# Self-attention: query and key projected once in compact form, their high and low parts placed in the score rows by transfers through DRAM, scores in two banks

## The chip, the core and the metric

The kernel runs on one core of a Trainium2 chip (trn2). The metric is the device time of one execution in microseconds. One further execution was recorded by the hardware profiler; all rows below come from it.

## The reference, cut to what matters

One decoder layer over x of shape (64, 64, 128): self-attention, cross-attention over a context of the same shape, and a feed-forward layer of 8 experts of which each token takes 2. The change is in the first part alone:

```python
x = x + attn(layernorm(x), Wq, Wk, Wv, Wo)        # 16 heads of 8, 4 key/value heads
# inside attn, for each of the 64 batches of 64 tokens:
q = (x @ Wq).reshape(b, s, 16, 8);  k = (x @ Wk).reshape(b, s, 4, 8);  v likewise
scores = q @ k.T * 8 ** -0.5 + slopes[h] * (key_pos - query_pos)
out = softmax(scores) @ v;  return out @ Wo
```

Each key head serves four query heads. Query, key and score products run in the fp32r format, so each operand is split into a high part (rounded to fp32r) and a low part (the rest), and three products high x high, low x high, high x low are added.

## The kernel before

Four stages follow each other, with a barrier between them: self-attention, cross-attention and routing, experts, combination. `self_attention` takes the batches in 16 steps of 4 (STEP = 4, 256 tokens a step). Each engine has its own program, written by hand: a `body(s, par)` for each step, of four slots b = 0 to 3, one for each batch (n = 4s + b). Engines meet only at semaphores, and each engine's order is that of its code; `pipeline` runs the body for all steps, the middle ones in a loop unrolled by two. `par` is the half of a double buffer.

What a slot holds on each engine (names as in the code, the line that the profile gives behind them):

- **TensorE**: the transpose of the row maxima of the batch before (`ps_z`, L456); the score product of batch n (`ps_s`, one bank for all, L463), needed only for its row maxima; six projection matmuls for the next step (`ps_proj`, L475 to L477), in slots 0 and 1 for the query, in 2 and 3 for the key. In slot 1 the product of probabilities with values and with ones for the last step's four batches (`ps_pv`, L489) and the values of the next step (L501); in slot 2 the transpose of the normalised tokens `xn` of step s + 2 (L508); in slot 3 the output projection of step s - 2 (L517). Last in each slot the transposed score product of batch n - 1 (`ps_st`, L525), whose exp gives the probabilities.
- **VectorE**: the row maxima (L365), the low parts of query and key (L358), statistics of the tokens two steps ahead (L380, L374), their normalisation (L390), the low part of `xT` (L397), two reciprocals (L407) and the normalised output `att` (L411), the residual (L385).
- **ScalarE**: the exp of batch n - 2 (L274), the copy of the transposed maxima into the score rows of batch n - 1 (L280), the high parts (L265), `v_bd` (L294), `xT` and its high part (L298, L299).
- **POOL** (GpSimd): the variance's power -0.5 (L230, L232) and zeroing four rows of `q_st` (L243).
- **SP** (SyncE) only issues transfers: the loads at the start (L178 to L194), and in each step four writes of the attention output to a DRAM scratch (L202) and, once they have landed, one transfer back in another order (L205).

The tiles that matter are `q_st` and `k_st`, the operands of both score products. Their 128 rows hold for the query: rows 0 to 31 the high part, 32 to 63 the high part again, 64 to 95 the low part, 96 and up the maxima and the position term; for the key: high, low, high. So one matmul over all rows adds the three products. For TensorE to write them so, the weights `wq` and `wk` are laid out with their columns three times (and zeros where a key head meets rows of another): each head index h is a 128-column weight of its own, so query and key need 4 x 3 matmuls of 256 tokens each. ScalarE then copies rows 0 to 95 from PSUM (rounding them), and VectorE overwrites 32 of the rows with PSUM less the rounded value:

```python
dst = st[0:96, 1 - par, :, 2 * (b % 2):2 * (b % 2) + 2, :].rearrange("p b h q -> p h b q")
nc.scalar.copy(dst, ps_proj[b % 2][0:96, :].rearrange("p (h b q) -> p h b q", h=2, b=STEP))
```

## Time and profile before

| what | value |
|---|---|
| median of 3 runs (lowest, highest) | 811.45 us (808.33, 813.88) |
| the profiled execution, its own time | 811.86 us |
| its span, first to last instruction | 810.0 us |
| mean granted TensorE clock | 0.932 of full |
| TensorE busy over the span | 666.4 us (82%) |
| VectorE busy | 573.5 us (71%) |
| ScalarE busy | 449.7 us (56%) |
| self-attention, roughly | 0 to 230 us of the span |

The span lies inside the execution's time and leaves 1.86 us around it. In the rows, PE is TensorE, PEld its weight load, DVE VectorE, ACT ScalarE; SPq is SP issuing a transfer. "Clock" is the granted TensorE clock as a share of full speed. A name like `sa_ps_s` is the tile `ps_s` of the self-attention.

### The profile page before, as it was taken

The numbers are of one execution on the slowest core, as the hardware profiler recorded it, in microseconds if no ns is written. First come the engines' busy times: TensorE is split into PE (matmuls) and PEld (weight loads), VectorE is DVE, ScalarE is ACT, GpSimd is POOL, SyncE is SP. The second block draws the span as 40 slices with busy tenths as digits, with TensorE's granted clock in tenths as the row PEclk, the third lists the DMA queues.
The fourth block names the chain that finished last, engine by engine and source line by source line (L and its number), as shares of the span: only waits on it lengthen the run. The fifth ranks groups of instructions, "written<-read, shape, count | busy, mean of one in ns | idle before, by whom it ended". The sixth has DMA issues, their size and how long they took to land. (4 is left out here: it accounts for less than half of the span.)

```text
span 810.0 us, 25063 instructions
## 1 busy us (share of the span) xinstructions
PE 666.4 (82%) x8867; PEld 588.9 (73%) x8867; DVE 573.5 (71%) x1642; ACT 449.7 (56%) x990; POOL 261.6 (32%) x354
## 2 busy tenths in 40 slices
PE   3788888888649999999999999999661499999930
PEld 2666666667438888888888888888550499999930
DVE  4677877876555777888888888977744367777715
ACT  3465655655326766666666666666420377777720
POOL 3122122122021112333333333332224057777640
PEclk9799999999859999999999999999985599999975
DMA  8101001001124000000000000000004122222109
GB/s 269 36 15 28 20 19 26 19 19 27 29 68 206 9 9 16 21 18 20 20 20 20 20 20 20 13 14 15 16 14 86 47 72 75 72 73 70 53 8 311
DMA packets 45433, 39.11 MB, mean 48 GB/s; under 512 B 14768, under 2 KB 41009, under 8 KB 45120
## 3 DMA queue, kind: packets, MB, share of 16 engines
q1 hardware_dynamic: 34704, 26.86, 11.6%
q0 software_dynamic: 4544, 8.47, 3.4%
q10 hardware_dynamic: 6128, 3.02, 1.4%
q8 instruction: 35, 0.57, 0.3%
q14 instruction: 22, 0.18, 0.1%
HBM read 24.48 MB, written 14.76 MB: 48 GB/s over the span
## 5 line engine op out<-in xcount | busy, mean ns | idle before, releaser
L1132 POOL DMA_INDIRECT results_by_token<-ex_y,ex_dest x78 | 79.8, 1023 | 25.3 <-issue 22.9
L1243 PE MATMUL ex_o<-ex_w_now,ex_hT 128*128 128x128 f32 x624 | 75.7, 275 | 0.0
L791 DVE TENSOR_REDUCE ca_neg_max<-ca_st 128x8 f32<-128x512 f32 x64 | 43.3, 677 | 44.3 <-PE ca_st L1007 26.1
L1243 PEld LDWEIGHTS ex_o<-ex_w_now,ex_hT 128*128 128x128 f32 x624 | 72.9, 192 | 0.0
L676 POOL DMA_INDIRECT rows_by_expert<-ro_rows,ro_place_u x64 | 63.6, 994 | 22.6 <-issue 22.3
L365 DVE TENSOR_REDUCE sa_z<-sa_ps_s 128x8 f32<-128x512 f32 x64 | 43.3, 676 | 38.9 <-PE sa_ps_s L463 37.9
L1045 PE MATMUL ca_m<-ca_wo,ca_oT 128*128 128x128 f32 x512 | 65.4, 283 | 2.3 <-DVE ro_logits L879 2.3
L1232 PE MATMUL ex_h<-ex_xT_hi,ex_w_now 128*128 128x256 f32 x312 | 63.2, 300 | 1.7 <-DVE ex_xT_lo L1204 1.7
L1156 ACT ACTIVATE ex_hT<-ex_h,ex_b_now 128x256 f32<-128x256 f32 x156 | 61.7, 473 | 5.0 <-PE ex_h L1232 4.5
L1045 PEld LDWEIGHTS ca_m<-ca_wo,ca_oT 128*128 128x128 f32 x512 | 62.4, 198 | 2.5 <-issue 2.5
L720 ACT COPY ca_q<-ca_p 128x512 f32<-128x512 f32 x64 | 37.6, 588 | 47.0 <-PE ca_p L946 46.9
L742 ACT COPY ca_v<-ca_p 128x512 f32<-128x512 f32 x64 | 37.4, 584 | 39.6 <-PE ca_p L955 39.3
L274 ACT ACTIVATE sa_probs<-sa_ps_st 128x512 f32<-128x512 f32 x64 | 38.5, 602 | 25.3 <-PE sa_ps_st L525 24.3
L1232 PEld LDWEIGHTS ex_h<-ex_xT_hi,ex_w_now 128*128 128x128 f32 x312 | 50.1, 199 | 2.0 <-DVE ex_w_now L1201 2.0
L778 DVE TENSOR_REDUCE ca_sums<-ca_raised 128x8 f32<-128x512 f32 x64 | 43.5, 680 | 10.3 <-ACT ca_raised L736 9.7
L711 ACT COPY ca_oT<-ca_o 128x512 f32<-128x512 f32 x64 | 34.4, 589 | 29.4 <-PE ca_o L987 28.8
L976 PE MATMUL ca_pt<-ident,ca_probs 128*128 128x128 f32 x256 | 41.2, 275 | 10.2 <-DVE ro_place L855 6.6
L783 DVE TENSOR_TENSOR ca_probs<-ca_raised,ca_recip 128x512 f32<-128x512 f32 x64 | 45.8, 715 | 2.9
L230 POOL TENSOR_TENSOR sa_var_eps<-sa_mean_var,sa_eps 128x2 f32<-128x2 f32 x16 | 3.1, 194 | 138.4 <-DVE sa_mean_var L374 129.9
L976 PEld LDWEIGHTS ca_pt<-ident,ca_probs 128*128 128x128 f32 x256 | 31.3, 140 | 20.5 <-DVE ro_place L855 7.4
L794 DVE TENSOR_TENSOR ca_low<-ca_st,ca_neg_max 128x512 f32<-128x512 f32 x64 | 44.3, 691 | 2.2
L1232 PE MATMUL ex_h<-ex_xT_lo,ex_w_now 128*128 128x256 f32 x156 | 45.1, 289 | 0.0
(198 smaller groups left out, 2022.9 us busy)
## 6 DMA issues: line engine op xcount, KB each, us to landing
ex_rows<-rows_by_expert SPq DMA_DIRECT2D x39, 130.0 KB, 2.2
w<-in_ff_w SPq DMA_DIRECT2D x2, 2048.0 KB, 9.9
co_both<-results_by_token SPq DMA_DIRECT2D x8, 512.0 KB, 8.1
ca_keys<-in_ctxT SPq DMA_DIRECT2D x16, 128.0 KB, 2.1
out_x<-x_sb ACTq DMA_DIRECT2D x8, 256.0 KB, 6.2
results_by_token<-ex_y,ex_dest POOLq DMA_INDIRECT x78
sa_scratch_even<-sa_att SPq DMA_DIRECT2D x32, 32.0 KB, 1.6
sa_attT<-sa_scratch_even SPq DMA_DIRECT2D x8, 128.0 KB, 2.1
```

Source lines behind the costliest of these rows:

```text
L365: nc.vector.tensor_reduce(z[:, b % 2, :, MAX_ROW:MAX_ROW + G1], ps_s[:, :].rearrange("p (a g k) -> p a g k", a=2, g=G1), axis=AX.X, op=ALU ...
L676: nc.gpsimd.indirect_dma_start(rows_dram, at, out_rows[:, 1 - par, t, k, :], None)\
L778: nc.vector.tensor_reduce(sums[:, :], raised[:, old, :, :], axis=AX.X, op=ALU.add).then_inc(S["summed"], 1)
L783: tt(probs[:, old, :, :], raised[:, old, :, :], recip[:, :].unsqueeze(2).broadcast_to([P, HALF, SEQ]), ALU.mult)\
L791: nc.vector.tensor_reduce(neg_max[:, u % 2, :], scores, axis=AX.X, op=ALU.max, negate=True)\
L794: tt(low[:, u % 2, :, :], scores, neg_max[:, u % 2, :].unsqueeze(2).broadcast_to([P, HALF, SEQ]), ALU.add)\
L976: ins = nc.tensor.transpose(ps_pt[:, a * P:(a + 1) * P], probs[:, r, 2 * a:2 * a + 2, :].rearrange("p b k -> p (b k)"), ident[:, :])
L1045: ins = nc.tensor.matmul(ps_m[:, 0:P], oT[:, t, c // 2, c % 2, :, :].rearrange("p b q -> p (b q)"), wo[:, c, :], start=(c == 0), stop=(c = ...
L1132: nc.gpsimd.indirect_dma_start(result_dram, at, y[:, q, h, :], None, bounds_check=TOPK * BATCH * SEQ - 1, oob_is_err=False)\
L1156: nc.scalar.activation(hT[:, par, c, :], ps_h[c][:, 0:ROWS], ACT.Gelu_apprx_tanh, bias=b1_now[:, par, c:c + 1]).then_inc(S["gelu"], 1)
L1232: ins = nc.tensor.matmul(ps_h[c][:, 0:ROWS], left, right[:, par, :], start=left is hi and right is xT_hi, stop=right is xT_lo)
L1243: ins = nc.tensor.matmul(ps_o[q][:, h * P:(h + 1) * P], hT[:, q, c, h * P:(h + 1) * P], w2_now[:, (slot - 1) % SLOTS, c, :], start=(c == 0 ...
```

## The change

Query and key are projected once, without repetition: `wq_full` holds the 4 x 32 query columns, `wk_full` the 32 key columns four times over. Six matmuls a step, all in slot 0 and for step s + 2, write `ps_proj`, one bank, query in its first half and key in its second. In slot 1 ScalarE rounds them into `q_parts` and `k_parts` (its copy fills both places of the high part), and VectorE writes the low part beside them. From there SP writes eight transfers a step into DRAM scratches laid out row by row (`q_dram`, `k_dram`), and a step later two transfers read rows 0 to 95 of `q_st` and `k_st` from them. The zeros of the key scratch are written once, ahead of the first step. So the front of the pipeline is one step longer (bodies begin at s = -3, and statistics, normalisation and `xT` are for step s + 3).

The freed bank becomes the second score bank. A slot's score product stands ahead of the transpose of the maxima and waits for the maximum of two batches before. The values product writes only the 32 columns that are read.

Cut from the diff: the splitting of the compact weights at the start (L326 to L330 before), the shift of statistics, normalisation and `xT` by one step on all engines, and the weights of the cross-attention, which are now turned in the two score banks instead of the two projection banks.

```diff
-    wq_hi, wq_lo = f32r("sa_wq_hi", HG, P), f32r("sa_wq_lo", HG, P)
-    wk_hi, wk_lo = f32r("sa_wk_hi", G1, P), f32r("sa_wk_lo", G1, P)
+    wq_full, wk_full = f32("sa_wq_full", HG, 32), f32("sa_wk_full", 4, G1, HD1)
+    wq_hi, wq_lo = f32r("sa_wq_hi", P), f32r("sa_wq_lo", P)
+    wk_hi, wk_lo = f32r("sa_wk_hi", P), f32r("sa_wk_lo", P)
...
+    q_parts, k_parts = f32r("sa_q_parts", 2, 3, TOK), f32r("sa_k_parts", 2, 3, TOK)
...
-    ps_proj = [pb("ps_proj0"), pb("ps_proj1")]
-    ps_s, ps_z, ps_st = pb("ps_s"), pb("ps_z"), pb("ps_st")
+    ps_proj = pb("ps_proj")
+    ps_s = [pb("ps_s0"), pb("ps_s1")]
+    ps_z, ps_st = pb("ps_z"), pb("ps_st")
...
+    q_dram = nc.dram_tensor("sa_q_scratch", (2, 32, 3, STEP, HG, SEQ), FP32).ap()
+    k_dram = nc.dram_tensor("sa_k_scratch", (2, 32, 3, STEP, G1, SEQ), FP32).ap()
...
+            sp.wait_ge(s_zero, 4)
+            sp.dma_start(k_dram.rearrange("x r a b g k -> (r a) x (b g k)"), zeros[0:MAX_ROW, :].unsqueeze(1).broadcast_to([MAX_ROW, 2, G1 * TOK]))\
+              .then_inc(s_kzero, 16)
+            sp.wait_ge(s_kzero, 16)
+
             def body(s, par):
 
+                if live(s + 1, STEPS):
+
+                    wait(sp, s_ST, STEP * s)
+                    wait(sp, s_written[1 - par], written(s + 1, 1 - par))
+                    for st, dram in ((q_st, q_dram), (k_st, k_dram)):
+                        sp.dma_start(st[0:MAX_ROW, 1 - par, :, :, :].rearrange("r b h q -> r (b h q)").bitcast(FP32),
+                                     dram[1 - par, :, :, :, :, :].rearrange("r a b h q -> (r a) (b h q)"))\
+                          .then_inc(s_placed[1 - par], 16)
+                if live(s + 2, STEPS):
+
+                    wait(sp, s_lo, 2 * (s + 3))
+                    if live(s, STEPS):
+                        wait(sp, s_placed[par], placed(s, par))
+                    for n, (parts, dram, size) in enumerate(((q_parts, q_dram, 32), (k_parts, k_dram, HD1))):
+                        for h in range(HG):
+                            rows = slice(size * h, size * h + size)
+                            to = dram[par, :, :, :, h, :].rearrange("r a b t -> r (a b) t")
+                            sp.dma_start(to[rows, :, :] if n else to,
+                                         parts[rows, par, :, :].rearrange("r a (b t) -> r (a b) t", b=STEP).bitcast(FP32))\
+                              .then_inc(s_written[par], 16)
                 if live(s - 1, STEPS):
                     wait(sp, s_att, s)
 
...
+            pipeline(sp, -2, STEPS + 1, body)
...
-            def high_part(s, par, b):
-
-                wait(act, s_proj, STEP * (s + 1) + b + 1)
-                if b == 0:
-                    wait(act, s_ST, STEP * s)
-                st = (q_st, k_st)[b // 2]
-                dst = st[0:96, 1 - par, :, 2 * (b % 2):2 * (b % 2) + 2, :].rearrange("p b h q -> p h b q")
-                nc.scalar.copy(dst, ps_proj[b % 2][0:96, :].rearrange("p (h b q) -> p h b q", h=2, b=STEP))\
+            def high_parts(s, par):
+
+                wait(act, s_proj, s + 3)
+                if live(s, STEPS):
+                    wait(act, s_written[par], written(s, par))
+                nc.scalar.copy(q_parts[:, par, 0:2, :], ps_proj[:, 0:TOK].unsqueeze(1).broadcast_to([P, 2, TOK])).then_inc(s_hi, 1)
+                nc.scalar.copy(k_parts[0:32, par, 0:3:2, :], ps_proj[0:32, TOK:2 * TOK].unsqueeze(1).broadcast_to([32, 2, TOK]))\
...
                                    ps_z[MAX_ROW:P, 0:256]).then_inc(s_rows, 1)
-                if live(s + 1, STEPS):
-                    for unit in ((), (0, 1), (2,), (3,))[b]:
-                        high_part(s, par, unit)
+                if b == 1 and live(s + 2, STEPS):
+                    high_parts(s, par)
...
+                if b == 1 and live(s + 3, STEPS):
+                    dve.wait_ge(s_stats, s + 4)
+                def low_parts():
+
+                    for m, (parts, rows) in enumerate(((q_parts, P), (k_parts, 32))):
+                        wait(dve, s_hi, 2 * (s + 3))
+                        nc.vector.tensor_tensor(parts[0:rows, par, 2 - m, :], ps_proj[0:rows, TOK * m:TOK * m + TOK],
+                                                parts[0:rows, par, 0, :].bitcast(FP32), ALU.subtract).then_inc(s_lo, 1)
...
-                if b == 1 and live(s + 1, STEPS):
-                    low_part(0)
+                if b == 1 and live(s + 3, STEPS):
+                    for t in range(TPS):
+                        ins = nc.vector.bn_aggr(mean_var[:, 1 - par, t, :], stats[:, 1 - par, t, :])
+                    ins.then_inc(s_aggr, 1)
                 if b == 1 and live(s + 2, STEPS):
-                    for t in range(TPS):
-                        ins = nc.vector.bn_aggr(mean_var[:, par, t, :], stats[:, par, t, :])
-                    ins.then_inc(s_aggr, 1)
...
+                if live(n, BATCH):
+
+                    wait(pe, s_placed[par], placed(s, par))
+                    wait(pe, s_reset, s - 1)
+                    wait(pe, s_max, n - 1)
+                    for a in range(2):
+                        ins = nc.tensor.matmul(ps_s[b % 2][:, a * 256:(a + 1) * 256],
+                                               q_st[:, par, b, 2 * a:2 * a + 2, :].rearrange("p h q -> p (h q)"),
+                                               k_st[:, par, b, :, :].rearrange("p g k -> p (g k)"), start=True, stop=True)
+                    ins.then_inc(s_S, 1)
                 if live(n - 1, BATCH):
 
                     wait(pe, s_max, n)
                     for a in range(2):
                         ins = nc.tensor.transpose(ps_z[:, a * P:(a + 1) * P], z[:, (b - 1) % 2, a, :], ident[:, :])
                     ins.then_inc(s_Z, 1)
...
+                if b == 0 and live(s + 2, STEPS):
+
+                    wait(pe, s_xTlo, s + 3)
+                    wait(pe, s_lo, 2 * (s + 2))
+                    for hi, lo, out in ((wq_hi, wq_lo, ps_proj[:, 0:TOK]), (wk_hi, wk_lo, ps_proj[:, TOK:2 * TOK])):
+                        nc.tensor.matmul(out, hi[:, :], xT_hi[:, par, :], start=True, stop=False)
+                        nc.tensor.matmul(out, lo[:, :], xT_hi[:, par, :], start=False, stop=False)
+                        ins = nc.tensor.matmul(out, hi[:, :], xT_lo[:, par, :], start=False, stop=True)
                     ins.then_inc(s_proj, 1)
...
-                            ins = nc.tensor.matmul(ps_t[64 * g2:64 * g2 + 64, m * P:(m + 1) * P],
-                                                   xT[:, 1 - par, m * SEQ:(m + 1) * SEQ], wv[:, :], start=True, stop=True)
+                            ins = nc.tensor.matmul(ps_t[64 * g2:64 * g2 + 64, m * P:m * P + 32],
+                                                   xT[:, 1 - par, m * SEQ:(m + 1) * SEQ], wv[:, 0:32], start=True, stop=True)
```

Two places in the order of the program, first TensorE in slot 0 of a middle step. Before: the transpose of the maxima, the scores, six query projections, the transposed scores.

```order
L456 MATMUL sa_ps_z<-ident,sa_z 128x128 x2
L463 MATMUL sa_ps_s<-sa_k_st,sa_q_st 128x256 x2
L475 MATMUL sa_ps_proj<-sa_xT_hi,sa_wq_hi 128x256
L476 MATMUL sa_ps_proj<-sa_xT_hi,sa_wq_lo 128x256
L477 MATMUL sa_ps_proj<-sa_xT_lo,sa_wq_hi 128x256
L475 MATMUL sa_ps_proj<-sa_xT_hi,sa_wq_hi 128x256
L476 MATMUL sa_ps_proj<-sa_xT_hi,sa_wq_lo 128x256
L477 MATMUL sa_ps_proj<-sa_xT_lo,sa_wq_hi 128x256
L525 MATMUL sa_ps_st<-sa_q_st,sa_k_st 128x256 x2
```

The same slot now (with the scores of the next slot behind it):

```order
L494 MATMUL sa_ps_s<-sa_k_st,sa_q_st 128x256 x2
L502 MATMUL sa_ps_z<-ident,sa_z 128x128 x2
L52 REGISTER_ALU
L509 MATMUL sa_ps_proj<-sa_xT_hi,sa_wq_hi 128x256
L510 MATMUL sa_ps_proj<-sa_xT_hi,sa_wq_lo 128x256
L511 MATMUL sa_ps_proj<-sa_xT_lo,sa_wq_hi 128x256
L509 MATMUL sa_ps_proj<-sa_xT_hi,sa_wk_hi 128x256
L510 MATMUL sa_ps_proj<-sa_xT_hi,sa_wk_lo 128x256
L511 MATMUL sa_ps_proj<-sa_xT_lo,sa_wk_hi 128x256
L561 MATMUL sa_ps_st<-sa_q_st,sa_k_st 128x256 x2
L494 MATMUL sa_ps_s<-sa_k_st,sa_q_st 128x256 x2
```

The scores moved ahead of the transpose, and the six projections of this slot are the whole step's; slots 1 to 3 have none.

Second, SP in two middle steps of before (the waits that stand in front of a transfer are in brackets, by the names of their semaphores: `sa_normalised` is counted by VectorE's `att`, `sa_att_out` by the landing of the writes):

```order
L202 DMA sa_scratch_odd<-sa_att 32x4x64 [waits sa_normalised]
L202 DMA sa_scratch_odd<-sa_att 32x4x64 x3
L52 ISA
L205 DMA sa_attT<-sa_scratch_odd 128x256 [waits sa_att_out_odd]
L52 REGISTER_ALU
L202 DMA sa_scratch_even<-sa_att 32x4x64 [waits sa_normalised]
L202 DMA sa_scratch_even<-sa_att 32x4x64 x3
L52 ISA
L205 DMA sa_attT<-sa_scratch_even 128x256 [waits sa_att_out_even]
```

One middle step of SP now (`sa_scoresT` is counted by TensorE's transposed scores, `sa_qk_lo_done` by VectorE's low parts, `sa_qk_parts_written` and `sa_qk_placed` by landed transfers):

```order
L52 ISA [waits sa_scoresT]
L219 DMA sa_q_st<-sa_q_scratch 96x1024 [waits sa_qk_parts_written_odd]
L219 DMA sa_k_st<-sa_k_scratch 96x1024
L52 ISA
L52 ISA [waits sa_qk_lo_done]
L231 DMA sa_q_scratch<-sa_q_parts 384x1x64 [waits sa_qk_placed_even]
L231 DMA sa_q_scratch<-sa_q_parts 384x1x64 x3
L231 DMA sa_k_scratch<-sa_k_parts 96x1x64 x4
L238 DMA sa_scratch_odd<-sa_att 32x4x64 [waits sa_normalised]
L238 DMA sa_scratch_odd<-sa_att 32x4x64 x3
L52 ISA
L241 DMA sa_attT<-sa_scratch_odd 128x256 [waits sa_att_out_odd]
```

Ten transfers and three kinds of waits were put ahead of the attention output of each step, in the same queue.

## Rows read from the trace of the kernel before

**Rows 1.** Windows, ten middle steps: length, busy time by engine, granted clock, DMA share, GB/s.
```profile
61.90:183.20 121.30, 101.88 (x1021) 82.50 (x1020) 96.38 (x191) 71.09 (x160) 27.79 (x30) 1.00 0.09 22
```

**Rows 2.** Groups by line, same stretch: busy us, mean ns; idle before.
```profile
L358 DVE TENSOR_TENSOR sa_q_st<-sa_ps_proj,sa_q_st 32x512 fp32r<-32x512 f32 x20 | 13.8, 689 | 0.8
L265 ACT CAST sa_q_st<-sa_ps_proj 96x512 fp32r<-96x512 f32 x20 | 11.4, 582 | 0.2
```

**Rows 3.** Timeline of one step: start us, length us, engine, line, idle before.
```profile
133.19 0.50 PE L463 MATMUL sa_ps_s<-sa_k_st,sa_q_st 128*128 128x256 f32 x2 [0.60 <-DVE sa_k_st L358]
...
134.12 0.28 PE L477 MATMUL sa_ps_proj<-sa_xT_lo,sa_wq_hi 128*128 128x256 f32 x1
...
136.56 1.07 PE L489 MATMUL sa_ps_pv<-sa_probs,sa_v_bd 128*32 128x256 f32 x16
...
138.42 1.09 PE L501 MATMUL sa_ps_t<-sa_wv,sa_xT 128*64 128x128 f32 x16
...
139.44 0.51 PE L525 MATMUL sa_ps_st<-sa_q_st,sa_k_st 128*128 128x256 f32 x2
...
139.92 0.48 PE L463 MATMUL sa_ps_s<-sa_k_st,sa_q_st 128*128 128x256 f32 x2
...
140.44 0.69 DVE L365 TENSOR_REDUCE sa_z<-sa_ps_s 128x8 f32<-128x512 f32 x1 [2.01 <-PE sa_ps_s L463]
...
141.91 0.43 PE L508 MATMUL sa_ps_t<-ident,sa_xn 128*128 128x128 f32 x2 [0.78 <-DVE sa_xn L390]
...
142.38 0.37 ACT L298 COPY sa_xT<-sa_ps_t 128x256 f32<-128x256 f32 x1 [0.64 <-PE sa_ps_t L508]
```

**Rows 4.** Timeline of the last step, without projections.
```profile
213.12 0.50 PE L525 MATMUL sa_ps_st<-sa_q_st,sa_k_st 128*128 128x256 f32 x2 [0.61 <-ACT sa_q_st L280]
...
213.66 0.60 ACT L274 ACTIVATE sa_probs<-sa_ps_st 128x512 f32<-128x512 f32 x1 [0.59 <-PE sa_ps_st L525]
...
214.28 0.36 ACT L280 CAST sa_q_st<-sa_ps_z 32x256 fp32r<-32x256 f32 x1
...
214.70 0.51 PE L525 MATMUL sa_ps_st<-sa_q_st,sa_k_st 128*128 128x256 f32 x2 [0.17 <-ACT sa_q_st L280]
```

**Rows 5.** Timeline of SP in the step of rows 3.
```profile
134.61 1.73 SPq L202 DMA_DIRECT2D sa_scratch_odd<-sa_att  x4
...
137.55 0.34 SPq L205 DMA_DIRECT2D sa_attT<-sa_scratch_odd  x1
```

**Rows 6.** DMA view: packets from 16 to 20 us; issues: KB each, us to landing.
```profile
DMA packets 519, 1.63 MB, mean 408 GB/s; under 512 B 60, under 2 KB 60, under 8 KB 519
...
rt_pad<-in_ff_pad SPq DMA_DIRECT2D x1, 130.0 KB, 5.6
...
sa_attT<-sa_scratch_even SPq DMA_DIRECT2D x8, 128.0 KB, 2.1
```

**Rows 7.** DMA view, 134.5 to 137.5 us: packets, queue (share of 16 engines), landing.
```profile
DMA packets 576, 0.13 MB, mean 44 GB/s; under 512 B 576, under 2 KB 576, under 8 KB 576
...
q1 hardware_dynamic: 576, 0.13, 20.7%
...
sa_scratch_odd<-sa_att SPq DMA_DIRECT2D x4, 32.0 KB, 1.6
```

**Rows 8.** Timeline: SP's last load, first score products of first and last step.
```profile
18.97 0.43 SPq L194 DMA_DIRECT2D rt_pad<-in_ff_pad  x1
...
25.68 0.77 PE L463 MATMUL sa_ps_s<-sa_k_st,sa_q_st 128*128 128x256 f32 x2 [1.48 <-DVE sa_k_st L358]
...
205.39 0.50 PE L463 MATMUL sa_ps_s<-sa_k_st,sa_q_st 128*128 128x256 f32 x2 [0.28 <-DVE sa_k_st L358]
```

**Rows 9.** Windows of the last step, columns as in rows 1.
```profile
204.00:208.00 4.00, 1.78 (x11) 1.21 (x10) 3.62 (x7) 1.64 (x4) 0.00 (x0) 1.00 0.04 8
...
209.00:210.00 1.00, 1.00 (x16) 0.54 (x12) 0.00 (x0) 0.00 (x0) 0.00 (x0) 0.50 0.15 33
...
212.00:217.00 5.00, 3.14 (x21) 2.30 (x19) 3.87 (x6) 3.06 (x7) 0.00 (x0) 1.00 0.01 2
```

More of the change, by code:

```diff
@@ L238, in body @@
                     wait(pool, s_ST, STEP * s)
-                    if live(s + 2, STEPS):
-                        wait(pool, s_rstd, s + 3)
+                    if live(s + 3, STEPS):
+                        wait(pool, s_rstd, s + 4)
                     wait(pool, s_reset, s - 1)
@@ L294, in slot @@
                         nc.scalar.copy(dst[:, :, :, HD1 * g2:HD1 * g2 + HD1], src).then_inc(s_vbd, 1)
-                if b == 2 and live(s + 2, STEPS):
-                    wait(act, s_T, s + 3)
-                    nc.scalar.copy(xT[:, par, :], ps_t[:, 0:TOK]).then_inc(s_xTf, 1)
-                    nc.scalar.copy(xT_hi[:, par, :], ps_t[:, 0:TOK]).then_inc(s_xThi, 1)
+                if b == 2 and live(s + 3, STEPS):
+                    wait(act, s_T, s + 4)
+                    nc.scalar.copy(xT[:, 1 - par, :], ps_t[:, 0:TOK]).then_inc(s_xTf, 1)
+                    nc.scalar.copy(xT_hi[:, 1 - par, :], ps_t[:, 0:TOK]).then_inc(s_xThi, 1)
             def body(s, par):
@@ L416, in body @@
                     slot(s, par, b)
-                    if isinstance(s, int) and s == -2 and b == 1:
+                    if isinstance(s, int) and s == -3 and b == 1:
                         split_weights()
@@ L437, in fold_weights @@
                     for j in range(4):
-                        ins = nc.tensor.transpose(ps_proj[c % 2][:, j * P:(j + 1) * P], src[:, 4 * (c % 2) + j, :], ident[:, :])
+                        ins = nc.tensor.transpose(ps_s[c % 2][:, j * P:(j + 1) * P], src[:, 4 * (c % 2) + j, :], ident[:, :])
                     ins.then_inc(s_turned, 1)
@@ L443, in slot @@
             def slot(s, par, b):
-                if isinstance(s, int) and s == -1 and b == 0:
-                    pe.wait_ge(s_split, 6)
+                if isinstance(s, int) and s == -2 and b == 0:
+                    pe.wait_ge(s_split, 9)
                 if isinstance(s, int) and s == 0 and b == 0:
@@ L513, in slot @@
                     wait(pe, s_res, s - 2)
-                    wait(pe, s_xTf, cap(s + 3, STEPS))
-                    wait(pe, s_xThi, cap(s + 3, STEPS))
+                    wait(pe, s_xTf, cap(s + 4, STEPS))
+                    wait(pe, s_xThi, cap(s + 4, STEPS))
                     for t in range(TPS):
```

115 lines of the change are left out of this document (50 added, 65 removed).

## The prediction

> **What bounds the kernel now.** I read four views, in this order. First the windows, to find the stage and see whether an engine is full: over the middle of the self-attention the granted clock is 1.00, TensorE is busy 101.9 of 121.3 us and VectorE 96.4, so none is full [rows 1]. The low part of the query runs 20 times there, twice a step, so the stretch holds ten steps of 12.13 us [rows 1, 2]. Second the timeline of one step, to see who waits for whom. The first score product of a step waits 0.60 us for the low part of the keys, the last thing VectorE does to the rows that it reads; and the transpose of the normalised tokens waits 0.78 us for VectorE, which could take them up only behind a maximum [rows 3]. Third the timeline of the last step, in which nothing is projected any more: a slot there lasts 1.58 us, from one transposed-score product to the next: 0.54 us to its exp, 0.60 exp, 0.36 for the row of maxima, 0.08 between [rows 4]. So the floor of a slot is a ping-pong between TensorE and ScalarE, and a step of 12.13 us is far above four of them, because projections, high parts and low parts lie in each slot of three engines. Fourth the DMA queues: they are nearly idle in mid-stage (a share of 0.09) [rows 1]. The change trades work of the engines in each slot for transfers, so what counts is the new period of a step, the new start, and whether the transfers stay inside the period.
>
> **The period, part by part.** *Projections*: 24 matmuls a step become 6, all in slot 0, so 18 go. Between 133.19 and 134.12 start two score products and six projections, 0.12 us a matmul, so 18 x 0.12 = 2.1 us of TensorE. The 6 that stay take 0.7 us, behind scores and transpose (0.5 us): 1.2, inside the 1.58 us in which slot 0 waits for ScalarE anyway. Cost nothing; if that cover were gone, 0.7 us.
> *High parts*: four ScalarE copies of 0.58 us become two over as many columns, one from 256 columns read twice: 2.3 to 1.2 us. *Low parts*: four VectorE subtractions of 0.69 us become two over half the columns: between 0.35 and 0.69 each, I take 0.45, so 0.9 instead of 2.8 us. VectorE falls from 9.6 to 7.7 us a step [rows 1, 2]. Neither bounds the period then.
> *Values product*: 16 matmul records from 138.42 to 139.44, 1.02 us [rows 3], now over 32 instead of 128 columns. The trace has no such form. Ends: 1.02 (the weight load alone sets it) and 0.26 (columns alone). I take 0.6.
> *Two score banks, scores ahead of the transpose*: the next score product no longer waits for the last maximum, nor for low parts of its own step.
> The longest chain of a new step, from one transposed-score product (ST) to the next:
> Slot 1: exp of the ST before it (0.54 + 0.60 + 0.06 = 1.20), the probabilities-by-values products 136.56 to 138.42 = 1.86, values 0.60: 3.66.
> Slot 2: ST 0.24; score to its maximum 0.52 (139.92 to 140.44), maximum 0.69, then the normalised tokens up to their transpose 0.78 (141.13 to 141.91), the transpose 0.20: 2.43.
> Slot 3: ScalarE takes xT 0.47 us after the transpose (141.91 to 142.38), two copies of 0.37 to 0.38, then exp 0.60 and the row of maxima 0.36 with 0.10 of gaps: 2.28 after the transpose, 2.08 after the ST.
> Slot 0: 1.58.
> Sum 9.75 us against 12.13 [rows 1, 3, 4]. With values at 0.26 it is 9.4, at 1.02 it is 10.2. If VectorE came free earlier in slot 2, that slot could shrink towards 1.6, which gives 8.9 as the lowest end.
>
> **The transfers in a period.** SP gets eight writes and two placings a step ahead of its five old ones; the placing waits for the transposed scores of slot 0, and it stands behind the old wait for the attention output. Take the first score product of a step as zero. The attention output is issued 1.42 later (133.19 to 134.61), the transfer back at 137.55, done issuing at 4.70 [rows 3, 5]. The next placing is issued then, and the first score product of the next step waits for it. Its length: the transfer back of 128 KB lands 2.1 us after issue; the placing brings 786 KB, 655 more, at the 408 GB/s of the start 1.6 us, at half that 3.2 [rows 6]. So it lands at 4.8 + 3.7 = 8.5 (10.1 at half rate), against a period of 9.75: hidden with 1.2 us to spare. The writes follow; four of the old ones take SP 1.73 us and gaps of 0.05, so eight take 3.7 us of issue [rows 5], done by about 9, ahead of the next attention output at 9.75 + 1.4. POOL's row reset and the new ScalarE wait for the writes of two steps ago end long before.
> Queue time: 1,920 packets of 256 B in writes, 512 old ones, 16 engines: 152 each. The four old writes of just this form took 20.7% of 16 engines in 3 us for 576 packets, 17 ns each [rows 7]: 2.6 us. With 1.9 for the placing and about 0.5 for the transfer back that is 5 us an engine in 9.75. The other end for a packet is 123 ns (519 packets of 3 KB on average filled 16 engines for 4 us) [rows 6]; I take 17, which is of the same form and size.
> The Trainium skill (DMA: Bandwidth & Descriptors, Specifications) speaks against the change here: transfers below 512 B per descriptor do a read-modify-write and miss line rate. The trace has 256 B packets at 17 ns, 15 GB/s an engine, so it shows no such loss at low load; were each twice as long, the sum would be 7.6 us an engine, still inside. The same page (Why a DMA increments its semaphore by 16) lets a DMA use the largest number up to 16 that divides both outer sizes, so the key writes from 8 partitions would use 8 engines; no run here shows it yet, and those eight would carry 176 packets instead of 152.
>
> **The start.** Before, the first score product is at 25.68. Now SP, behind its last load (issued 18.97, landing 5.6 later at 24.6), zeroes the key scratch with 786 KB, at 408 GB/s landed at 26.6, and waits for it. Then eight writes (3.7, the last lands 1.6 after its issue at 30.0) to 31.7, the placing 3.9 to 35.6. So the first score product comes at 35.7, 10.0 later [rows 6 to 8]. Ends: 32 (zeroing hidden) and 40 (half rate). What hid the start before, weight splitting and the loads, is done by then; TensorE idles longer. The second step's parts are placed by 43, in time for a start at about 45.
>
> **The sum.** Before, the first score product of the last step is at 205.39: 179.7 us for 15 periods, 2.2 less than 15 x 12.13, since the first and last steps lack work [rows 8]. I keep the 2.2. New: 35.7 + 15 x 9.75 - 2.2 = 179.8, so 25.6 us earlier. What comes after (last step, weights of the cross-attention, later stages) is unchanged. From the profiled execution's own 811.86 us (span 810.0) that is 786.2; its distance to the median of the runs, 811.45, is 0.4, so I say 786.5. In general: time = 811.86 + 10.0 - 15 x (12.13 - period); it breaks even at a period of 11.46. A measurement of this kernel can tell about 1%, some 8 us.
>
> **Rivals.**
> *A, the round trip becomes the period.* The attention output, the transfer back and the placing stand in one row on SP; the period is 4.8 us plus the landing. For it: the slack is only 1.2 us, and placing, writes and attention output share one queue. Against it: the queue is empty now. If the placing takes 5.1 to 6.6 us, the period is 9.9 to 11.4 and the time 788 to 811; at the middle, 10.7, 800.
> *B, slower: TensorE's clock falls.* TensorE loses 2.5 us of work a step and stands in slots 2 and 3 at about half busy. For it: between 204 and 208 it was busy 1.78 of 4 us, and at 209 the granted clock was 0.50. Against it: from 212 to 217, busy 3.14 of 5 us, it stayed at 1.00 [rows 9]. At 0.50 in slot 1 alone the chain grows by 1.86 + 0.6 to 12.2, the time to 823. It turns slower when the low clock covers 70% of slot 1 (1.7 of 2.46 us).
> *C, slower: the queues fill.* From 60 ns a packet (152 x 60 + 2.4 = 11.5) the engines of the DMA bound the period; at 123 it is 21 us and the time 950. Against it: 17 ns in the only row of this form.
>
> **How the numbers follow.** The forecast 0.66, its own range 774 (period 9.2, start 32) to 797 (period 10.3, start 38); A 0.16; B 0.11; C 0.07. Faster by over 1% (below 803.7): 0.66 and 0.10 of A, 0.76. Slower (above 820): most of B and C, 0.13. Within 1%: the rest of A and partial B or C, 0.11. The range for 8 in 10 is 774 to 811: it leaves out little of the forecast below, and B and C above.
>
> **What would show it.** Right: issues of the attention output 9.5 to 10.2 us apart; the first score product near 35.7; no wait of the first score product for the placed rows; a DMA share near 0.5; granted clock 1.00. Wrong: that score product waiting for the placing DMA (A), 0.50 in the windows (B), a DMA share over 0.9 (C), a values product that still takes 1 us, or a start past 40.

## The result, and the profile of the changed kernel

The changed kernel takes 804.34 us (median of 20 runs, 800.51 to 808.84), the kernel before 809.43 beside it (20 runs, 806.6 to 813.88): a ratio of 0.994, 95% interval 0.9922 to 0.9957. It is faster, by 5 us (0.6%, the interval leaves out 1) where 25 were forecast. The profiled execution took 805.75 us, its span 803.9, against 811.86 and 810.0.

I read the result from the end of the stage back. First score products of the first and last step, timeline of TensorE:

```profile
38.19 0.77 PE L494 MATMUL sa_ps_s<-sa_k_st,sa_q_st 128*128 128x256 f32 x2 [12.15 <-DMA sa_k_st<-sa_k_scratch]
...
202.50 0.80 PE L494 MATMUL sa_ps_s<-sa_k_st,sa_q_st 128*128 128x256 f32 x2 [2.72 <-DMA sa_k_st<-sa_k_scratch]
```

Before they stood at 25.68 and 205.39 [rows 8]. So the start is 12.5 us later and the fifteen periods take 164.3 us instead of 179.7, 10.95 a step; the last step begins 2.9 us earlier. (The attention outputs show the same: 71.37 to 192.36 in eleven steps, 11.0, and 10.65 in five steps in a row.) The stage is what limits the gain, and both rows already name the wait: placed rows. A step on SP, by its timeline (start, length of the issue):

```profile
126.89 1.88 SPq L238 DMA_DIRECT2D sa_scratch_even<-sa_att  x4
129.98 0.34 SPq L241 DMA_DIRECT2D sa_attT<-sa_scratch_even  x1
130.81 0.32 SPq L219 DMA_DIRECT2D sa_q_st<-sa_q_scratch  x1
131.16 0.43 SPq L219 DMA_DIRECT2D sa_k_st<-sa_k_scratch  x1
131.80 2.82 SPq L231 DMA_DIRECT2D sa_q_scratch<-sa_q_parts  x4
134.66 2.83 SPq L231 DMA_DIRECT2D sa_k_scratch<-sa_k_parts  x4
137.53 1.88 SPq L238 DMA_DIRECT2D sa_scratch_odd<-sa_att  x4
140.62 0.34 SPq L241 DMA_DIRECT2D sa_attT<-sa_scratch_odd  x1
141.18 0.32 SPq L219 DMA_DIRECT2D sa_q_st<-sa_q_scratch  x1
```

From 131.80 to 139.41 there is no gap above 0.04 us: writes and output are issued back to back, and what stands between is the 1.2 us that SP waits for its own output before it sends it back. SP's program is a closed ring of 10.65 us: each step of it begins as soon as the last one ends. That the output waits not for VectorE, but for SP, is in the timeline of all engines around it:

```profile
134.66 2.83 SPq L231 DMA_DIRECT2D sa_k_scratch<-sa_k_parts  x4
134.74 0.42 DVE L447 TENSOR_TENSOR sa_att<-sa_ps_pv,sa_recip 128x256 f32<-128x256 f32 x1
135.86 0.30 PEld L494 LDWEIGHTS sa_ps_s<-sa_k_st,sa_q_st 128*128 128x128 f32 x2 [1.64 <-issue]
135.87 0.57 PE L494 MATMUL sa_ps_s<-sa_k_st,sa_q_st 128*128 128x256 f32 x2 [1.44 <-DMA sa_k_st<-sa_k_scratch]
```

The output is ready at 135.16 and issued at 137.53, behind eight writes; so it is in each of the eleven steps (the next: ready at 147.22, issued at 148.15). The placing issued at 130.81 has landed at 135.87, and TensorE stood idle for it, as it did in nine steps between 60 and 180 us, 12.7 us in all. Windows of the two halves of that step (columns as in [rows 1]), and issues of the middle stretch with KB and us from issue to landing:

```profile
130.80:135.80 5.00, 2.33 (x14) 1.72 (x14) 4.18 (x8) 2.71 (x7) 0.15 (x1) 1.00 0.90 239
135.80:141.20 5.40, 5.33 (x48) 4.09 (x48) 2.52 (x8) 2.38 (x5) 1.03 (x3) 0.68 0.33 64
```

```profile
q1 hardware_dynamic: 31593, 16.72, 57.6%
...
sa_q_st<-sa_q_scratch SPq DMA_DIRECT2D x11, 384.0 KB, 3.8
sa_k_st<-sa_k_scratch SPq DMA_DIRECT2D x11, 384.0 KB, 4.6
```

The engines of the DMA are full only while placing and writes run together, and the clock, 1.00 before, falls in the half that follows TensorE's wait. The last placing has no writes of query and key behind it, only the four of an output:

```profile
197.26 0.47 SPq L219 DMA_DIRECT2D sa_q_st<-sa_q_scratch  x1
...
200.00:201.00 1.00, 0.00 (x0) 0.00 (x0) 0.00 (x0) 0.41 (x1) 0.00 (x0) 1.00 1.05 299
```

The score product that waits for it stands at 202.50, 5.2 us after that issue, and its `k_st` half lands 4.7 us after its own, against a median of 4.6 with the writes. So with the writes gone the placing takes as long, and it keeps the engines of the DMA full. The values product, which the trace of before did not have in this form, ran from 141.29 to the transposed scores at 141.88.

### The profile page after: what moved, and what is told of

Read it like the earlier page. It is cut to its first block and busy times, and to the rows that moved or that the text cites. A ratio compares the mean times of both kernels' runs of the same rounds, so it can differ in the third digit from the quotient of the medians.

```text
span 803.9 us, 24509 instructions
## 1 busy us (share of the span) xinstructions
PE 635.8 (79%) x8579; PEld 553.6 (69%) x8579; DVE 533.4 (66%) x1613; ACT 429.5 (53%) x958; POOL 258.3 (32%) x354
## 5 line engine op out<-in xcount | busy, mean ns | idle before, releaser
L494 PE MATMUL sa_ps_s<-sa_k_st,sa_q_st 128*128 128x256 f32 x128 | 30.3, 322 | 28.3 <-DMA sa_k_st<-sa_k_scratch 28.1
L814 DVE TENSOR_REDUCE ca_sums<-ca_raised 128x8 f32<-128x512 f32 x64 | 43.5, 679 | 10.5 <-ACT ca_raised L772 9.9
L1023 PE MATMUL ca_o<-ca_pT,ca_v 64*64 64x64 f32 x2048 | 44.8, 226 | 0.0
```

What stands on the lines that cost most here:

```text
L814: nc.vector.tensor_reduce(sums[:, :], raised[:, old, :, :], axis=AX.X, op=ALU.add).then_inc(S["summed"], 1)
L1023: ins = nc.tensor.matmul(ps_o[b][64 * h1:64 * h1 + 64, (2 * a + old) * SEQ:(2 * a + old + 1) * SEQ], v_all[keys_of, owner, tile, HD2 * h:H ...
```

## The experiments

Each ratio is against the kernel before, run beside the experiment; its median was between 805.97 and 811.0 us, so ratios compare closely and microseconds only roughly. Three theories were told apart. **I**: SP's serial program is the period. **Q**: the queues' packets and the way through DRAM are. **C**: the granted clock is.

**1. The order of one instruction.** The transfer back waits for the output of the same step; here it is issued a body later, behind the placing, where the output has long landed.

```diff
+                if live(s - 2, STEPS):
+                    wait(sp, s_out[par], STEP * moved(s - 2, par))
+                    sp.dma_start(attT[:, par, :], by_head[par]).then_inc(s_move[par], 16)
                 if live(s + 2, STEPS):
...
-                    wait(sp, s_out[1 - par], STEP * moved(s - 1, 1 - par))
-                    sp.dma_start(attT[:, 1 - par, :], by_head[1 - par]).then_inc(s_move[1 - par], 16)
```

> In SP's body the transfer back of the attention output (with its wait for the landed writes) moves behind the next placing; every transfer stays. Theory I (SP's serial program is the period: 0.9 placing, 5.7 eight writes, 1.9 attention output, 1.2 wait for its landing, 0.3 transfer back, about 0.5 between, 10.6 us): 1.2 + 0.3 leave the path from output to placing, SP's chain is then 9.2 us and the chain of the engines of 9.8 us takes over; about 15 x 0.9 us less, 788 to 794 us. Theory Q (the DMA queues are full behind the placing, which lands 5 us after its issue): the same packets, period stays 10.6 to 11, 802 to 806 us. Theory C (the clock at half in places stretches the steps): 802 to 806 us.

Measured: 788.5 us, 0.976 of before (0.9723 to 0.9797). SP's timeline:

```profile
130.09 0.32 SPq L219 DMA_DIRECT2D sa_q_st<-sa_q_scratch  x1
130.45 0.42 SPq L219 DMA_DIRECT2D sa_k_st<-sa_k_scratch  x1
131.07 0.34 SPq L224 DMA_DIRECT2D sa_attT<-sa_scratch_odd  x1
131.75 2.63 SPq L234 DMA_DIRECT2D sa_q_scratch<-sa_q_parts  x4
134.43 2.83 SPq L234 DMA_DIRECT2D sa_k_scratch<-sa_k_parts  x4
137.35 1.83 SPq L241 DMA_DIRECT2D sa_scratch_even<-sa_att  x4
139.67 0.32 SPq L219 DMA_DIRECT2D sa_q_st<-sa_q_scratch  x1
```

From placing to placing it is 9.58 us here; over eleven steps (69.55 to 175.91) the mean is 9.67. From the output at 128.01 on, four outputs in a row are issued 0.03 us after VectorE has them ready (137.32 for the one at 137.35), SP having done its last key write 0.07 to 0.13 us before: SP's program and the engines' chain are now of one length. Same bytes, same packets, and the mean DMA share rose to 0.65 to 0.68: against Q. The clock came back to 1.00 from 80 to 180 us with no more work for TensorE, so its dips were a consequence of the wait: against C as a cause. The move has a price: behind the placing the transfer back lands 4.4 us after its issue (median) instead of 2.1, and TensorE waits for it 8.8 us between 60 and 180 us, where it now waits for placed rows not at all.

**2. Four writes more.** Each query write cut in two, the same bytes and packets.

```diff
                         for h in range(HG):
+                            for part in (slice(0, 3),) if n else (slice(0, 2), slice(2, 3)):
```

> Each of the four query writes of a step is cut into two transfers, parts 0 and 1 and part 2; the same bytes and data packets, four more issues on SP a step. Theory I: 4 x 0.67 = 2.7 us more a step, 14 steps, about 842 us (836 to 846), with attention outputs 13.3 us apart. Theory Q: packets unchanged, 804 to 808 us. Theory C: unchanged, 802 to 808 us.

Measured: 818.39 us in the one run, outputs 11.83 us apart (73.70 to 203.80) against 11.0.

```profile
126.66 3.79 SPq L232 DMA_DIRECT2D sa_q_scratch<-sa_q_parts  x8
130.50 2.82 SPq L232 DMA_DIRECT2D sa_k_scratch<-sa_k_parts  x4
```

The eight query writes take SP 3.82 us on average, where four took 2.99 in the changed kernel, and the step grows by the same 0.8. Bytes do not move it, issue time does. My number was off: I expected 2.7 us more a step and 842 us, because I priced half a write like a whole one.

**3. No transfers after the first two steps.** The writes and placings are left out from step 2 on, so that score rows keep the old tokens' parts, the output differs from the reference and the tokens go to other experts; its total says nothing, only the stage is read.

```diff
-                if live(s + 1, STEPS):
+                if isinstance(s, int) and 0 <= s + 1 < 2:
...
-                if live(s + 2, STEPS):
+                if isinstance(s, int) and 0 <= s + 2 < 2:
```

> Writes and placings of query and key are left out from step 2 on, so the score rows keep steps 0 and 1; the engines do all their work. It measures the chain of the engines alone. Theories I and Q: the forecast's chain holds, period 9.75 us (9.4 to 10.2), first scores of the last step at 38.2 + 144 = 182 us, time 783 to 788 us. Theory C (clock, not transfers): the period stays above 10.5 us and the time near 804 us.

Measured: outputs 9.34 us apart (69.38 to 172.12), clock 1.00 from 80 us on. That is the engines' own chain, forecast as 9.75; without the last of the eleven, 8.41 us, it is 9.43.

**4. One score bank.** The score product goes back behind the transpose, into one bank.

```diff
+                    wait(pe, s_max, n)
                     for a in range(2):
-                        ins = nc.tensor.matmul(ps_s[b % 2][:, a * 256:(a + 1) * 256],
+                        ins = nc.tensor.matmul(ps_s[0][:, a * 256:(a + 1) * 256],
```

> Undo one part: one score bank and the transpose of the maxima ahead of the scores again; all else as in the changed kernel. Theory I: the slots have slack that SP's chain of 10.6 us hides, so within 3 us of the changed kernel, 802 to 808 us. Rival (the second bank is what gains): the one wait for the last maximum costs about 0.3 us in a slot, 15 x 1.2 = 18 us, 820 us.

Measured: 802.12 us, 0.9944 (0.9921 to 0.9967), outputs 10.95 us apart (69.10 to 189.59): the same as the changed kernel. While SP is the period, the second bank brings nothing; what it brings beside a shorter ring wasn't tried.

**5. Which forms cost SP how much.** Seven forms behind the last step, each issued into an empty queue, all twice (the second turn within 0.02 us of the first).

```diff
+                sp.dma_start(forms[0:32, :, 0, :], cut(0, 32)).then_inc(s_forms, 16)
+                sp.wait_ge(s_forms, 16 * (count + 1))
...
```

> The changed kernel with fourteen DMAs more on SP behind its last step, each one waited for before the next is issued, so that nothing stands in its queue: seven forms, each twice. 32 partitions x 12 x 64 floats (a query write), 8 x 12 x 64 (a key write), 16 x 12 x 64, 32 x 4 x 64, 32 x 768 in one piece a partition, 8 x 768, 128 x 768. If the issue time belongs to the form: the query write takes 0.6 us and the key write 0.65 again, and the whole ones 0.4. If it is the queue that holds SP back in the step (full of the packets of the writes ahead): both take 0.45 us or less here. Only the issue times are read; the time of the kernel is that of the changed one and some 40 us.

```profile
223.75 0.60 SPq L253 DMA_DIRECT2D sa_forms<-sa_q_parts  x1
226.14 0.69 SPq L255 DMA_DIRECT2D sa_forms<-sa_q_parts  x1
228.52 0.58 SPq L257 DMA_DIRECT2D sa_forms<-sa_q_parts  x1
230.91 0.32 SPq L259 DMA_DIRECT2D sa_forms<-sa_q_parts  x1
232.44 0.32 SPq L261 DMA_DIRECT2D sa_whole<-sa_q_parts  x1
234.21 0.29 SPq L263 DMA_DIRECT2D sa_whole<-sa_q_parts  x1
235.82 0.35 SPq L265 DMA_DIRECT2D sa_whole<-sa_q_parts  x1
```

In the order of the expectation: the query write 0.60, the key write 0.69, 16 partitions 0.58, the query write's first third (4 pieces a partition) 0.32, then whole rows of 32, 8 and 128 partitions 0.29 to 0.35. So 0.6 to 0.7 belongs to the form: twelve pieces a partition cost 0.3 us more than four or one, and fewer partitions don't make it cheaper. In the steps, where the queue is in use, a query write takes 0.75 on average (2.99 for four) and a key write 0.71 (2.83 for four), so some 0.1 us of the query's is not of the form.

**6, 7, 8. One write for the queries and one for the keys**, in place of four each (7 with the transfer back moved too, 8 with the key write first).

```diff
-                        for h in range(HG):
...
+                    row, part = 3 * TOK * HG, STEP * HG * SEQ
+                    q_to = q_dram[par, :, :, :, :, :].rearrange("r a b h t -> h r (a b) t")
+                    k_to = bass.AP(k_dram.tensor, par * 32 * row, [[HD1 * row + SEQ, G1], [row, HD1], [part // STEP, 3 * STEP], [1, SEQ]])
```

> The changed kernel with one write of all four heads for the queries and one for the keys in place of four each: the same bytes, the same 1,920 pieces of 256 bytes, two instructions on SP in place of eight. Theory I: SP's program of 10.65 us loses 5.65 and gains two issues of at most 1.6 us each, and at 6.4 to 8.2 us is no longer the bound; the engines' chain of 9.44 us is, with what waits for placed rows are left: 785 to 793 us. Theory Q (the queues' packets and the way through DRAM bound the period): the packets are the same, 800 to 806 us. Rival: one issue of 1,536 pieces costs SP four times that of 384 (2.6 and 2.8 us): 804 us, no change.

> One write for the queries and one for the keys, and the transfer back behind the next placing. Theory I: SP's program is 5 to 7 us, the period is the engines' chain, 9.44 us against the 9.44 to 9.76 of the version with the transfer moved alone: 783 to 788.5 us, and TensorE waits for placed rows hardly at all. Theory Q: the placed rows are what PE waits for, in about the same amount as with eight writes: 788 us or more and a wait for placed rows in each step. If merging costs SP as much as eight issues: 788.5 us, the same as the moved transfer alone.

> The kernel with one write for the queries and one for the keys (836.4 us, where the query write took SP 0.55 us and the key write behind it 6.0 to 6.6), with the key write issued first. If SP is held by the transfers that stand before an instruction (the way out of the 1,536 pieces of the query write: 5.5 us at 72 GB/s): the key write takes 0.7 us or less, the query write 0.55, and the first attention output behind them is held instead, 3.5 us or more; the time stays within 8 us of 836. If the issue time belongs to the form of the key write (its heads lie along a diagonal): it takes 6 us again and the query write 0.55.

Measured: 836.41 us, 1.0349 (1.0315 to 1.0383); with the transfer moved 820.73, 1.0158 (1.0139 to 1.0178); with the keys first 833.02 in one run. All my numbers for 6 and 7 were wrong in sign. SP in 6:

```profile
139.13 0.43 SPq L219 DMA_DIRECT2D sa_k_st<-sa_k_scratch  x1
139.83 0.54 SPq L231 DMA_DIRECT2D sa_q_scratch<-sa_q_parts  x1
140.43 6.26 SPq L231 DMA_DIRECT2D sa_k_scratch<-sa_k_parts  x1
146.73 2.71 SPq L237 DMA_DIRECT2D sa_scratch_even<-sa_att  x4
```

and in 8:

```profile
150.46 0.65 SPq L231 DMA_DIRECT2D sa_k_scratch<-sa_k_parts  x1
151.16 1.48 SPq L231 DMA_DIRECT2D sa_q_scratch<-sa_q_parts  x1
154.08 6.05 SPq L237 DMA_DIRECT2D sa_scratch_odd<-sa_att  x4
```

The long issue is always behind the large query write, whatever stands there: keys 6.3 in the one, outputs 6.05 for four instead of 1.88 in the other. So SP is held by the transfers ahead of it, and not by the form of the key write, as 8 was to tell. One number of 8 was missed: the query write itself took 1.48 here, behind the merged key write, where 0.55 was expected. Why they leave so slowly, in two windows of 6:

```profile
154.00:155.00 1.00, 0.68 (x4) 0.30 (x2) 1.00 (x2) 0.41 (x2) 0.00 (x0) 1.00 1.02 266
...
157.00:158.00 1.00, 1.00 (x11) 1.00 (x9) 0.94 (x3) 0.37 (x1) 0.00 (x0) 1.00 0.32 72
```

While the query write drains, the DMA share is flat at 0.32 and the rate 72 GB/s, against 266 at a full share: the write does not fill the 16 engines, and a share of 0.32 is the time of 5.1 of them. 1,536 pieces of 256 bytes at 72 GB/s are 5.5 us, what SP stands still. The Trainium skill (DMA: Bandwidth & Descriptors, Why a DMA increments its semaphore by 16) has a rule for the number: a DMA takes the largest number of engines up to 16 that divides the outermost size on both sides. My merged write has 128 partitions on one side and 4 heads outermost on the other, so 4 engines by that rule. The trace is near it and does not show it: four full engines would be a share of 0.25, no view here counts engines, and the view itself runs a little over 1.00 when all are full. No merged write with another outermost size was tried, so that few engines, and not the 1,536 pieces in one instruction, make it slow stays an argument. The bytes were the same, and the kernel was 3.5% slower than before.

**9. Tokens ahead of the maximum**, on top of 1: in slot 2 VectorE normalises first.

```diff
+                if b == 2 and live(s + 3, STEPS):
+                    wait(dve, s_rstd, s + 4)
...
                 maxima()
```

> The version with the transfer back behind the next placing (788.5 us, attention outputs 9.44 to 9.76 us apart), and in slot 2 VectorE normalises the next tokens ahead of the maximum. There TensorE waits for the normalised tokens, 11.8 us in the stretch 60:180. Theory I (SP's program is the bound as soon as it is longer than the engines' chain): that program now costs 10.65 less the 1.2 us wait for the attention output, 9.4 us, so a chain shortened by some 0.5 us a step gives 0 to 0.1 us a step: 785 to 789 us. Rival, the engines' chain of 9.44 us is what bounds it: 0.55 us a step for 15 steps goes, 779 to 782 us. If the maximum's delay is on the chain itself: 790 us or more.

Measured: 787.96 us, 0.975 (0.973 to 0.9771): no change against 1, in theory I's range. The wait for `xn` fell from 11.8 to 6.9 us in 60:180, but the outputs were no closer (68.20 to 178.14, 10.0 us each, most of them 9.4 and 10.5 in turn). So the time is in the range and the reason is not the one I gave: in the long steps around 93, 113 and 133 us SP stands 1.4 to 1.5 us between its transfer back and its writes, till the low parts are there.

```profile
113.94 0.40 DVE L397 TENSOR_TENSOR sa_k_parts<-sa_ps_proj,sa_k_parts 32x256 fp32r<-32x256 f32 x1
...
114.37 2.60 SPq L234 DMA_DIRECT2D sa_q_scratch<-sa_q_parts  x4
```

In this step TensorE had before waited 1.11 us for the transfer back (at 107.54) and was then granted 0.50 from 108 to 110 us. Five of the six windows of 20 us between 60 and 180 us are at 0.90 or 0.91 here, against 0.97 to 1.00 in 1.

**10. The start.** On top of 9, the zeroing of the keys' scratch goes ahead of the rest of the input, and the fifteen loads for later stages are issued on SP at the end of steps 0 and 1.

```diff
+                if isinstance(s, int) and s in (0, 1):
+                    for dst, src in later_loads[0:3] if s == 0 else later_loads[3:]:
+                        sp.dma_start(dst, src).then_inc(s_later, 16)
```

> The version with the transfer back behind the placing and the tokens ahead of the maximum (788.0 us), and the start changed: the zeroing of the keys' scratch goes ahead of the rest of the input, and the fifteen loads for later stages are issued in SP's steps 0 and 1 behind the attention output. The first score product, at 38.2 us in the changed kernel, waited for placed rows 12 us there. Theory: the first writes come 6 to 10 us earlier, the first score product stands at 28 to 32 us, and of that 2 to 5 us are given back as fifteen issues of 0.3 to 0.7 us delay SP in two steps: 780 to 785 us. Rival, the loads in SP's program delay placed rows by as much as the start gains: 786 to 790 us.

Measured: 787.87 us, 0.9758 (0.9712 to 0.9804). The rival was right:

```profile
28.30 0.76 PE L496 MATMUL sa_ps_s<-sa_k_st,sa_q_st 128*128 128x256 f32 x2 [2.71 <-DMA sa_k_st<-sa_k_scratch]
```

The first score product came 9.6 us earlier than in 9 (37.91), the second attention output 2.0 earlier (66.18 against 68.20): twelve loads in one step had cost SP 6.3 us. The start was late through the order on SP, and what is taken off SP at one place was paid at another.

**11. The key writes on POOL**, on top of 9. POOL waits in a one-column addition ahead of the four DMAs.

```diff
-                    for n, (parts, dram, size) in enumerate(((q_parts, q_dram, 32), (k_parts, k_dram, HD1))):
...
+                    nc.gpsimd.tensor_tensor(past_wait[:, :], zeros[:, 0:1], zeros[:, 0:1], ALU.add).then_inc(s_past, 1)
+                    for h in range(HG):
+                        rows = slice(HD1 * h, HD1 * h + HD1)
+                        pool.dma_start(k_dram[par, rows, :, :, h, :].rearrange("r a b t -> r (a b) t"),
```

> The same 788.0 us version with the four key writes issued by POOL, which is busy 5.6 of 20 us, in place of SP. Theory I: SP's program loses 2.83 us and is 6.6 us; the outputs, 9.4 and 10.4 us apart in turn there, come at the engines' chain, 9.0 to 9.4 us: 778 to 784 us. Rival 1, the engines' chain alone makes the 9.8: 788 us, no change. Rival 2, POOL takes over 1 us an issue and the keys are placed late, TensorE waiting for them in each step: over 792 us.

Measured: 781.92 us, 0.9678 (0.9631 to 0.9725). POOL and SP:

```profile
139.21 2.36 POOL L297 DMA_DIRECT2D sa_k_scratch<-sa_k_parts  x4 [0.32 <-issue]
```

```profile
136.96 2.63 SPq L235 DMA_DIRECT2D sa_q_scratch<-sa_q_parts  x4
142.53 1.75 SPq L242 DMA_DIRECT2D sa_scratch_odd<-sa_att  x4
```

POOL takes 0.59 us a write, and SP, done with its writes at 139.59, waits till 142.53 for the output instead of the output for SP. The time is in the range of theory I, but the distance of the outputs is not: 9.87 us on average (64.46 to 173.04), where 9.0 to 9.4 was expected, and 10.0 in 9. Of the 5.1 us by which the output at 173.04 comes earlier than its like in 9, 3.7 are there at the second output already.

**12. The start of 10 on top of 11**, the loads two a step.

```diff
+                if isinstance(s, int) and 0 <= s < 8:
+                    for dst, src in later_loads[2 * s:2 * s + 2]:
```

> The version with the key writes on POOL (781.9 us, first score product at 35.8 us) and the earlier start of the one before it (28.3 us), but with two of the fifteen loads a step in steps 0 to 7 in place of twelve in one. SP's program has 9.4 - 6.6 = 2.8 us of slack a step there, and two loads take 0.9: theory I says that they cost nothing, and that 7.5 us of start are gained: 773 to 777 us. Rival, the loads' bytes delay the placed rows or the engines' chain does not take up the earlier start: 780 us or more.

Measured: 780.68 us beside a kernel before of 811.0 on that chip, 0.9629 (0.9599 to 0.966), the lowest ratio of all, though its interval overlaps that of 11, and some 4 us by the two ratios where 5 to 9 were expected. The first score product stands at 26.62, 9.2 us earlier than in 11, and the next stage began 6.7 us earlier (201.72 against 208.46, by the issue of its first load). The spans differ by 3.4 us only (781.8 and 778.4): the other half of the 6.7 was lost in the later stages, and I don't know by what. In the stage itself the steps are 10.3 us apart (54.72 to 167.86). One of the long ones, TensorE and two windows:

```profile
118.61 1.13 PE L574 MATMUL sa_ps_t<-sa_wo,sa_attT 128*128 128x128 f32 x4 [1.84 <-DMA sa_attT<-sa_scratch_even]
...
121.46 0.41 PE L530 MATMUL sa_ps_proj<-sa_xT_hi,sa_wk_hi 128*128 128x256 f32 x1
...
130.79 0.28 PE L530 MATMUL sa_ps_proj<-sa_xT_hi,sa_wk_hi 128*128 128x256 f32 x1
```

```profile
116.00:118.00 2.00, 0.77 (x7) 0.53 (x5) 2.00 (x5) 1.51 (x4) 2.00 (x4) 1.00 1.06 223
...
120.00:122.00 2.00, 2.00 (x11) 2.00 (x11) 1.37 (x4) 0.96 (x2) 0.00 (x0) 0.50 0.32 66
```

The output projection waits 1.84 us for the transfer back, which now stands behind the placing; TensorE, busy 0.77 of 2 us, is then granted 0.50 (1.2 GHz), and a projection matmul takes 0.41 us, against 0.28 a step later at full clock. So the wait that came with the change of experiment 1 costs twice here; how much of the 9.2 us it took was not measured. A transfer back on another queue than the placing, so that it does not land behind it, wasn't tried.

## Why the prediction was wrong, point by point

- **The engines' chain**: right within 0.4 us. 9.75 us forecast, 9.34 with the transfers out, 9.67 with them and SP's order mended (experiments 3 and 1). The values product took 0.59 us where I had taken 0.6; that was luck, a value between two ends of which no row of before could say more. Experiment 1, at 788.5, seems to give back the 786.5 of the forecast, and that too is in part luck: its last step starts at 185.85, 6.0 us later than forecast, the kernel before took 806.26 beside it, and the gain is 17.8 us of the 25 forecast.
- **"The transfers in a period"**: this step failed, in two terms and one omission. *"so eight take 3.7 us of issue"* was sized by the four old writes, which have four pieces a partition; the new ones have twelve pieces a partition and take 0.6 to 0.7 each in an empty queue (experiment 5), 5.7 us for the eight in the step shown and 5.6 to 6.6 in the others. *"So it lands at 4.8 + 3.7"*: the placing landed 5.0 after its issue (130.81 to 135.87), near the 5.3 that I gave it at half rate, and not because of the writes behind it: the last placing, which has none, took 5.2. By itself this term would have cost next to nothing, 4.8 + 5.0 = 9.8 against a period of 9.75. And I asked only whether the round trip of the output fits in the period and whether the writes end *"by about 9, ahead of the next attention output at 9.75 + 1.4"*. In the same count, with the output at 137.53 as 1.42, they end at 12.0 (148.10), and that output is ready at 11.1 (147.22), as forecast. What I left out is what follows when it does not fit: the delay is not paid once, it comes back in each step, for all of SP's issues and its one wait in a row, 10.65 us, are a period of their own. With my own 3.7 that sum would have been 8.7, and hidden; the size of one issue decided it.
- **Rival A** forecast the place and the size: TensorE waits for placed rows, the period is between 9.9 and 11.4, the time 788 to 811. Its mechanism was partly right: the round trip is in SP's ring, and moving it out of the ring gave 1.3 us a step back (10.95 to 9.67). But the round trip alone is not the bound, the writes are the larger half of the ring.
- **Rival B**: the clock did fall, to 0.91 in four of seven windows of 20 us (60 to 200 us). Of TensorE's nine waits for placed rows between 60 and 180 us it fell behind the four longest (1.44 to 2.78 us) and stayed at 1.00 behind the other five. It is not what set the period: it went with the wait in experiment 1, and five steps in a row at 10.6 to 10.7 us hold windows at 0.91 and at 1.00. It came back where TensorE waited for another transfer (experiments 9 and 12), and in 9 the low parts behind it were late.
- **Rival C**: out. 1,481 packets in 5 us on 16 engines at a share of 0.90 are 49 ns each, the placing's large ones among them, under the 60 from which it would have bound the period; the share of the whole stretch is 0.58, 0.5 was forecast. But that the row of the four old writes *"shows no such loss"* read too much into it: at 17 ns a packet an engine moves 15 GB/s, and the large packets of [rows 6] go at 408 GB/s on 16 engines, 25 each. What makes the small ones slower no run here tells.
- **The start**: 38.2 against 35.7. The zeroing was over 0.9 us sooner (first write at 25.70, not 26.6), but the writes took 5.6 us instead of 3.7, and from the placing's issue at 33.00 to the scores it was 5.2 instead of 3.9: the same two terms.
- **The sum**: of the 22.7 us by which the last step starts later than forecast (202.5 against 179.8), 2.5 are the start and 20.2 the fifteen periods.
- Left open: in two of eleven steps (output at 93.49 and 169.45) the transfer back left 1.4 to 1.7 us later after its output than in the others. They are the outputs of steps 3 and 10, and behind the outputs of the same two steps the period is lengthened in experiments 1 (10.97 and 10.34 us), 2 (13.04 and 13.05) and 4 (12.05 and 12.00), and in 3, without the transfers, it is not (9.32 and 9.33). So it comes with the transfers, at a fixed step and not at a fixed time; the cause stays open. It is most of why the mean is 11.0 where five steps in a row take 10.65. And the profiled executions differ by 6.1 us where the stage explains 2.9; the rest lies in the later stages, within the spread of the runs.

## What to carry to other kernels

Sum each queue's program as you sum an engine's: every issue at the price of its own form, every wait for a transfer of its own in between, and hold the sum against the period. Place a wait so that it is over before the queue comes to it: one instruction moved was worth 1.8% here. Then look at what that transfer now stands behind: it landed 2.3 us later after its issue, and TensorE came to wait for it. Before merging small transfers look at the outermost size that each side is left with, and afterwards at the DMA share: a low flat one, with the issuing queue held for microseconds, points to a transfer on few engines.

## What the runs showed of the hardware

- An issue on SP took 0.27 to 0.35 us for 8, 32 or 128 partitions in whole rows, 0.57 to 0.70 for twelve pieces of 256 bytes a partition, for 96 as for 384 pieces, all in an empty queue (experiment 5); a merged one of 1,536 pieces 0.54, but then the next instruction was held 6 us (experiment 6).
- Placing and writes together moved 266 GB/s on a full share; the merged query write in pieces of 256 bytes 72 GB/s on a share of 0.32 (both experiment 6).
- The placing of 768 KB landed 4.6 to 4.7 us after the issue of its second half, with the eight writes behind it and without them; the transfer back of 128 KB took 2.1 us with the queue empty (changed kernel) and 4.4 behind the placing (experiment 1).
- POOL issued a key write in 0.59 us (2.36 for four), no slower than SP, and its writes landed 2.5 us later (experiment 11).
